# Eight-core four-layer kernel: the first slot's steps set between the mixer's tiles, the second layer's tail fetched slot by slot

## The chip, the cores and the metric

The kernel runs on the 8 cores of one Trainium2 chip. The metric is the device time of one execution in microseconds, which is that of the slowest core. Each pair of cores has one of the 4 sequences. Both cores of a pair compute all 512 tokens up to the last layer's keys and values, and each computes half of the queries of the last attention and writes half of the output (128 features by 256 tokens).

## What is computed

The reference is a chain of four blocks, each with a residual and a layer norm. What matters here is its first part:

```python
x = L0_attn_x                                   # [4, 512, 128]
x = layernorm(x + mixer(x))                     # u = x W_in + b_in; h_t = A h_(t-1) + u_t B; y = h C; y + x D
for i in range(6):                              # the second block; its sum with the input is normed at the end
    x = attn_layer(shift(x), Wqkv[i], q_scale[i], k_scale[i], Wo[i]) + x
    x = ffn_layer(shift(x), ln_g[i], ln_b[i], W1[i], b1[i], W2[i], b2[i]) + x
# then 16-head attention over 512 tokens with a soft clamp, and a gated feed-forward, each with residual and norm
```

`attn_layer` projects 128 features to queries, keys and values of 16 heads of 64, norms queries and keys per head, turns them by rotary tables with a scale, attends within windows of 32 tokens and the window before, and projects back with `Wo`. `shift` moves half of the features by one token.

## The kernel before, in words

**Tiles and slots.** Tokens are cut into 4 tiles of 128. One layer of the second block on one tile is a slot: slot `s` is layer `s // 4`, tile `s % 4`, 24 slots in all. Each engine runs a loop over `p` with an order written out by hand, in which `at(stage, p - k)` does a stage of slot `p - k`. So each pass holds the projections of slot `p`, scores of slot `p - 1`, weighing of `p - 2`, output and feed-forward of `p - 3`. Engines run their queues in order and meet by semaphores alone.

**The mixer, ahead of the loop.** PE multiplies by `W_in`, DVE scans, PE multiplies by `C` (L318, L321). Then comes a layer norm by tiles: DVE makes tile t's mix (`mixture`, L995), PE its mean (`m_mean`, L327), DVE subtracts and squares (`center`, L1000 and L1002), PE makes the variance (`m_var`, L332), ACT a logarithm and an exponential for the inverse root (`mixer_deviation`, L701 and L703), and DVE multiplies two halves of 64 partitions into `xa`, the second one moved by a token (`normalise`, L1009). Means share one PSUM bank and variances another, so the variance product of a tile waits for the logarithm of the tile before. POOL multiplies the same once more for a copy of the input (`keep_input`, L1309). DVE's `small` (L970 to L978) makes constants out of what the DMAs bring: a bf16 identity, the mask, the centering matrix, and factors for the last layers.

**Weights.** The projection weights of a layer are six chunks of 128 x 512 floats: 0 and 1 queries, 2 and 3 keys, 4 and 5 values. Each is split into a high and a low part of the fast fp32 kind: ACT copies the high part (`split_weights`, L714), POOL subtracts for the low part (L1315). For the first layer SP issues chunks 2, 3, 0, 1, then the identity, the mask and the rotary table, then the scales, then chunks 4 and 5. ACT and POOL split all six in the order 0 to 5, ahead of ACT's `mixer_deviation` of any tile and of POOL's `keep_input`.

**A slot's first steps.** ACT copies the high part of the input tile (`split_x`, L727), DVE subtracts for the low part (L1027), PE projects a chunk by three products (`project`, L347 to L349) in the order 2, 3, 0, 1, 4, 5. ACT squares query and key chunks (L732), DVE multiplies them by the slot's rotary table (`rotate`, L1035) and sums the squares by heads (L1041), and holds the sums off zero (`guard_norms`, L1046). POOL makes the slot's table (`rotary_table`, L1328), adds the sine parts (`add_sine`, L1335), and scales the heads (`scale_heads`, L1341) with inverse norms of ACT. PE transposes (`turn`, L355). The mask and identity are first used by PE in slot 0's scores; PE waits for three steps of `constants_done` between the mixer and the loop.

**The tail of a layer** is `Wo`, `W1` and `W2`, four pieces of 272 KB in one of two buffers (`tail_piece`, L237). Its first reader is `out_projection` (L415). Layer 0's tail is issued ahead of the loop, and layer 1's right behind the copies of zeros into the second value buffer (L259). Layers from 2 on are fetched in the slots. In the loop SP issues each slot's window copies of values (`window_values`, L271 to L275) and the weight chunks of the next layer (`next_weights`, L248: three in the first slot of a layer, three in the second).

Of the kernel before, what the change touches and what calls it, by code (L numbers as in the profile page):

```python
# [75 lines left out]
def program(nc, a, out):  # L76
    with ExitStack() as ctx:
# [112 lines left out]
        def at(stage, s, *args):  # L190

            if 0 <= s < SLOTS:
                stage(s, *args)

        def in_last(stage, s, *args):

            if SLOTS - TILES <= s < SLOTS:
                stage(s - (SLOTS - TILES), *args)
# [14 lines left out]
        with nc.Block() as block:  # L213
            @block.sync
            def _(sp):
                sp.dma_start(raw_x, a["x"]).then_inc(D["start"], 16)
                sp.dma_start(w_mix, a["w_mix"]).then_inc(D["start"], 16)
                sp.dma_start(cols[:, :], a["cols"]).then_inc(D["cols"], 16)

                def first_weights(*chunks):  # L220
                    for c in chunks:
                        part = slice(c * CHUNK, (c + 1) * CHUNK)
                        sp.dma_start(raw[:, part], a["wqkv"][0, :, part]).then_inc(wqkv_in[c], 16)

                first_weights(2, 3, 0, 1)
                sp.dma_start(ident[:, :], a["ident"]).then_inc(D["consts"], 16)
                sp.dma_start(mask_f, a["mask"]).then_inc(D["consts"], 16)
                sp.dma_start(rope[:, :, :, :], a["rope"]).then_inc(D["consts"], 16)

                def scales(i):  # L230
                    sp.dma_start(qks[:, i % 2, :, :], a["qks"][i:i + 1].to_broadcast([P, 4, E])).then_inc(qks_in[i % 2], 16)

                def tail_piece(i, k):

                    n = (TAIL if i < DEPTH else LAST) // TAIL_PIECES
                    src = a["tail"][i] if i < DEPTH else a["last"]
                    sp.dma_start(tail[:, i % 2, n * k:n * (k + 1)], src[:, n * k:n * (k + 1)]).then_inc(tail_in[i % 2] if i < DEPTH else D["last"], 16)  # L237

                def layer_tail(i):
                    for k in range(TAIL_PIECES):  # L240
                        tail_piece(i, k)

                def next_weights(i, c):

                    part = slice(c * CHUNK, (c + 1) * CHUNK)
                    sp.wait_ge(w_low[c], i + 1)
                    if i + 1 < DEPTH:
                        sp.dma_start(raw[:, part], a["wqkv"][i + 1, :, part]).then_inc(wqkv_in[c], 16)  # L248
                    else:
                        sp.dma_start(raw[:, part], a["wqkv1"][:, part]).then_inc(wqkv_in[c], 16)  # L250

                scales(0)
                first_weights(4, 5)
                layer_tail(0)
                scales(1)
                sp.wait_ge(S["set_up"], 10)
                for z in range(2):
                    rows, other = slice(E * z, E * z + E), slice((1 - z) * CHUNK, (2 - z) * CHUNK)
                    sp.dma_start(v_block[rows, 1, :, other], v_block[rows, 0, :, other]).then_inc(D["stored"], 16)  # L259
                layer_tail(1)  # L260

                def window_values(s):

                    t, dst = s % TILES, v_block[:, s % 2]
                    after(sp, weighed[1], s - 1)
                    for z in range(2):
                        part = slice(z * CHUNK, (z + 1) * CHUNK)
                        sp.wait_ge(v_kept[z], s + 1)
                        for w in range(WINDOWS):
                            if w:  # L270
                                sp.dma_start(dst[E * z:E * z + 2 * W, w, part], v[W * (w - 1):W * (w + 1), s % 2, part]).then_inc(v_in[s % 2], 16)  # L271
                            else:
                                if t:
                                    sp.dma_start(dst[E * z:E * z + W, w, part], v[P - W:P, (s - 1) % 2, part]).then_inc(v_in[s % 2], 16)
                                sp.dma_start(dst[E * z + W:E * z + 2 * W, w, part], v[0:W, s % 2, part]).then_inc(v_in[s % 2], 16)  # L275

                for s in range(SLOTS):
                    i, t = s // TILES, s % TILES
                    if t == 3 and i >= 1:

                        sp.wait_ge(S["out_done"], TILES * i)
                        if i + 1 < DEPTH:
                            scales(i + 1)
                        tail_piece(i + 1, 0)
                    if s == 1:
                        sp.wait_ge(D["stored"], 32)
                    window_values(s)
                    for c in ((2, 3, 0), (1, 4, 5), (), ())[t]:
                        next_weights(i, c)
                    if t == 3 and i >= 1:  # L290
                        for k in range(1, TAIL_PIECES - 1):
                            tail_piece(i + 1, k)
                    if t == 0 and i >= 2:
                        for k in range(TAIL_PIECES - 1, TAIL_PIECES):
                            tail_piece(i, k)
                for k in range(TAIL_PIECES - 1, TAIL_PIECES):
                    tail_piece(DEPTH, k)
                for h in range(2):
                    sp.wait_ge(S["c_normed"], 3 + h)
                    sp.dma_start(out[:, half_columns(1, h)], L["c_out"][:, half_columns(1, h)]).then_inc(D["stored"], 16)  # L300
                sp.wait_ge(D["stored"], 64)

            @block.tensor
            def _(pe):
                reader = {}

                def claim(name, semaphore, count):

                    if name in reader:
                        pe.wait_ge(*reader[name])  # L310
                    reader[name] = (semaphore, count)
                    return bank.get(name)
# [37 lines left out]

                def turn(s, c):
                    pe.wait_ge(scaled[c], s + 1)
                    g = claim(TURNS[c], kept[c], s + 1)
                    for k in range(4):
                        last = nc.tensor.transpose(g[:, k * P:(k + 1) * P], qk[:, c, k * P:(k + 1) * P], ident[:, :])  # L355
                    last.then_inc(turned[c], 1)
# [287 lines left out]


                mixer()
                pe.wait_ge(S["constants_done"], 3)
                for p in range(SLOTS + BEHIND):
                    at(out_projection, p - 3, 0)
                    at(out_projection, p - 3, 1)  # L650
# [36 lines left out]
            def _(act):  # L687
# [221 lines left out]
                    act.wait_ge(S["ln_var"], t + 1)  # L909
                    inverse_root(mixed[:, tile_of(t)], bank["f1"][:, 0:P], EPS_LN, (S["ln_logged"], t + 1), S["ln_rstd"])  # L910

                for c in range(6):
                    split_weights(0, c)
                act.wait_ge(S["set_up"], 9)
                for t in range(TILES):
                    mixer_deviation(t)
                for p in range(SLOTS + BEHIND):
                    at(keep_output, p - 3, 1)
                    at(keep_values, p - 1, 0)
                    at(keep_values, p - 1, 1)  # L920
                    at(exponents, p - 2)
                    at(split_x, p)
                    at(keep_turned, p - 1, 2)
                    at(keep_turned, p - 1, 3)
                    at(keep_probs, p - 2, 0)
# [33 lines left out]
            def _(dve):  # L959
# [8 lines left out]
                def small():  # L968
# [8 lines left out]
                    nc.vector.scalar_tensor_tensor(out=gamma[:, :], in0=g(0), scalar=1.0, in1=gamma[:, :], op0=ALU.add, op1=ALU.mult).then_inc(S["gamma_done"], 1)  # L977
                    nc.vector.tensor_scalar(rest[:, :], cols[:, COL_L1 + 1:COL_L1 + 3], -1.0, 1.0, ALU.mult, ALU.add).then_inc(S["gamma_done"], 1)  # L978

                def mixer():  # L980
                    dve.wait_ge(D["cols"], 16)
                    dve.wait_ge(S["decayed"], 1)
# [27 lines left out]

                    mixture(0)
                    mixture(1)
                    for t in range(TILES):
                        center(t)
                        if t == TILES - 1:
                            small()
                        if t + 2 < TILES:
                            mixture(t + 2)
                        if t > 1:
                            normalise(t - 2)  # L1020
                    normalise(TILES - 2)
                    normalise(TILES - 1)


                def split_x(s):
                    dve.wait_ge(S["split_high"], s + 1)
                    nc.vector.tensor_tensor(xs_low[:, s % 2, :], xa[:, tile_of(s % TILES)], xs_high[:, s % 2, :].bitcast(F32), ALU.subtract).then_inc(S["split_low"], 1)  # L1027

                def rotate(s, c):

# [224 lines left out]
                for p in range(SLOTS + BEHIND):  # L1255
# [2 lines left out]
                    in_last(key_mix, p - 4)  # L1258
                    at(add_attention, p - 3)
                    at(sum_squares, p - 1, 0)  # L1260
                    at(split_x, p)
                    at(sum_squares, p - 1, 1)
                    at(guard_norms, p - 1, 0)
                    at(sum_weights, p - 2)
# [28 lines left out]
            def _(pool):  # L1293
# [60 lines left out]
                        nc.gpsimd.tensor_tensor(sums1[:, pair % 2, :, :], before, weights1[:, u % 4, :, :], ALU.add).then_inc(S["sum_done"], 1)  # L1354

                set_up()
                for c in range(6):
                    split_weights(0, c)
                for t in range(TILES):
                    keep_input(t)  # L1360
                for p in range(SLOTS + BEHIND):
                    at(rotary_table, p)
                    at(add_sine, p - 1, 3)
                    split_next(p - 1, 0)
                    at(scale_heads, p - 1, 2)
# [90 lines left out]
```

## Time and profile before

| what | us |
|---|---|
| median of 3 runs | 539.49 |
| lowest, highest | 536.93, 542.1 |
| the profiled execution | 540.06 |
| its span on the slowest core, core 5 | 538.2 |
| spans of all cores | 530.1 to 538.2 |
| busy on core 5: PE, ACT, DVE, POOL | 486.3, 422.5, 418.1, 310.0 |

The span runs from the first to the last instruction of a core; the execution's time is a little longer than the longest span. Busy times are sums over a whole span, in which the start, the 24 slots and the last layers have different limits. In the rows below, a timeline row gives start, duration, engine, line, operation, the tile written and those read, and a count where like instructions in a row were merged; in brackets stands how long the engine was idle ahead of it and what ended the idle time.

### The profile page before, as it was taken

Reading aid. Unit: us, or ns where it says so; the run is one execution under the profiler, and the core shown is the slowest. Engines: PE = TensorE matmul, PEld = TensorE weight load, DVE = VectorE, ACT = ScalarE, POOL = GpSimd, SP = SyncE. Lnnn points to the kernel's source line nnn. Section 1 sums busy time; section 2 is a strip of 40 time slices with the busy share of each in tenths; the row PEclk is TensorE's granted clock in tenths of the full one; section 3 lists DMA queues with packets and bytes.
Section 4 is the critical chain, followed back from the end, with each engine's and each line's share of the span. In section 5 each row is a group of like instructions: output and inputs, shape, how many; then the busy total and the mean of one; then the engine's idle time right before and its main releaser. Section 6 shows DMA issues by size and latency. Waiting matters only on the chain. (4 is left out here: it accounts for less than half of the span.)

```text
span 538.2 us, 19042 instructions; the slowest of 8 cores (530.1 to 538.2 us)
## 1 busy us (share of the span) xinstructions
PE 486.3 (90%) x7480; PEld 404.7 (75%) x7480; DVE 418.1 (78%) x720; ACT 422.5 (79%) x910; POOL 310.0 (58%) x292
## 2 busy tenths in 40 slices
PE   4468899998999999999989998999999798969995
PEld 2346788997889898899978987888898777745554
DVE  3579899996999899999979998999899554443343
ACT  2345699885998889988878887998787676689995
POOL 5577597763878459766586764976655100006640
PEclk9989999998999999999989999999999999999999
DMA  8944312542345332444323543235431300000000
GB/s 172 242 137 118 111 41 71 131 85 93 74 123 149 89 106 68 114 149 130 84 63 100 150 98 104 69 104 150 121 99 46 92 2 2 0 1 1 1 2 11
DMA packets 28280, 47.09 MB, mean 87 GB/s; under 512 B 5152, under 2 KB 7072, under 8 KB 28192
## 3 DMA queue, kind: packets, MB, share of 16 engines
q1 hardware_dynamic: 28192, 45.87, 32.0%
q8 instruction: 61, 1.00, 0.8%
q14 instruction: 27, 0.22, 0.2%
HBM read 20.29 MB, written 0.13 MB: 38 GB/s over the span
## 5 line engine op out<-in xcount | busy, mean ns | idle before, releaser
L1341 POOL TENSOR_TENSOR qk<-qk,rnorm 128x512 f32<-128x512 f32 x96 | 98.4, 1044 | 103.4 <-ACT rnorm L741 103.4
L1335 POOL TENSOR_TENSOR qk<-products 128x512 f32<-128x512 f32 x96 | 122.0, 1281 | 14.3 <-DVE products L1035 14.2
L1035 DVE TENSOR_TENSOR products<-ps_gg,table 128x1024 f32<-128x1024 f32 x72 | 85.5, 1213 | 0.0
L690 ACT ACT_TABLE_LOAD x53 | 68.0, 1283 | 1.7 <-PEq L1450 0.7
L1354 POOL TENSOR_TENSOR v_block<-v_block 128x514 f32<-128x514 f32 x21 | 24.3, 1156 | 76.0 <-ACT v_block L865 74.8
L1041 DVE TENSOR_REDUCE norm<-square 128x8 f32<-128x512 f32 x96 | 65.0, 678 | 0.7
L1315 POOL TENSOR_TENSOR w_split<-raw,w_split 128x512 fp32r<-128x512 f32 x36 | 46.1, 1284 | 14.1 <-ACT w_split L714 14.1
L347 PE MATMUL ps_gg<-w_split,xs_high 128*128 128x512 f32 x96 | 43.3, 451 | 5.9 <-DVE products L1035 4.6
L732 ACT ACTIVATE square<-ps_gg 128x512 f32<-128x512 f32 x72 | 42.8, 594 | 7.2 <-PE ps_gg L349 7.1
L397 PE MATMUL ps_s<-v_block,pT 128*32 128x128 f32 x1536 | 47.1, 274 | 0.0
L415 PE MATMUL ps_f<-oT,tail 128*128 128x128 f32 x384 | 46.8, 275 | 0.0
L397 PEld LDWEIGHTS ps_s<-v_block,pT 128*32 128x32 f32 x1536 | 40.4, 110 | 8.4 <-issue 8.1
L375 PE MATMUL ps_s<-kT,qT 64*32 64x64 f32 x3072 | 37.7, 223 | 8.9 <-issue 8.9
L415 PEld LDWEIGHTS ps_f<-oT,tail 128*128 128x128 f32 x384 | 44.9, 192 | 0.1
L375 PEld LDWEIGHTS ps_s<-kT,qT 64*32 64x32 f32 x3072 | 36.1, 105 | 11.4 <-issue 9.9
L438 PE MATMUL ps_f<-f_x,tail 128*128 128x128 f32 (+3 forms) x288 | 42.1, 282 | 0.3 <-DVE f_x L1107 0.3
L438 PEld LDWEIGHTS ps_f<-f_x,tail 128*128 128x128 f32 (+1 forms) x288 | 35.6, 178 | 6.9 <-issue 4.6
L783 ACT ACTIVATE oT<-ps_gg 128x512 f32<-128x512 f32 x48 | 26.6, 593 | 17.1 <-PE ps_gg L405 17.1
L349 PE MATMUL ps_gg<-w_split,xs_low 128*128 128x512 f32 x96 | 38.5, 401 | 0.0
L348 PE MATMUL ps_gg<-w_split,xs_high 128*128 128x512 f32 x96 | 38.5, 401 | 0.0
L773 ACT ACTIVATE probs<-probs 128x1024 f32<-128x1024 f32 x24 | 25.4, 1057 | 16.0 <-DVE probs L1061 15.9
L1035 DVE TENSOR_TENSOR products<-ps_o,table 128x1024 f32<-128x1024 f32 x24 | 29.2, 1215 | 4.1 <-ACT square L732 4.1
(232 smaller groups left out, 1205.3 us busy)
## 6 DMA issues: line engine op xcount, KB each, us to landing
v_block<-v SPq DMA_DIRECT2D x144, 128.0 KB, 2.4
raw<-in_wqkv SPq DMA_DIRECT2D x42, 256.0 KB, 4.1
tail<-in_tail SPq DMA_DIRECT2D x24, 272.0 KB, 4.2
v_block<-v SPq DMA_DIRECT2D x84, 64.0 KB, 2.0
v_block<-v_block SPq DMA_DIRECT2D x2, 512.0 KB, 10.6
qks<-in_qks SPq DMA_DIRECT2D x6, 128.0 KB, 4.0
tail<-in_last SPq DMA_DIRECT2D x4, 176.0 KB, 2.7
rope<-in_rope SPq DMA_DIRECT2D x1, 512.0 KB, 7.8
```

The lines of the kernel that those rows point to most:

```text
L347: nc.tensor.matmul(g, xs_high[:, s % 2, :], weights(s, 0)[:, part], start=True, stop=False)
L375: last = nc.tensor.matmul(ps_s[W * w:W * w + W, z * CHUNK + E * pair:z * CHUNK + E * pair + 2 * W], qT[rows, pair, W * w:W * w + W], kT[ro ...
L397: last = nc.tensor.matmul(heads(ps_s[W * w:W * w + W, P * pair:P * pair + P]), pT[:, pair, W * w:W * w + W], values[:, w, pair, :, :], sta ...
L415: last = nc.tensor.matmul(bank["f0"][:, 0:P], wo[:, pair * C:(pair + 1) * C], oT[:, pair, :], start=(pair == 0), stop=(pair == PAIRS - 1))
L438: last = nc.tensor.matmul(f[0:size, j * HCOLS:j * HCOLS + n], w1[:, lo + j * P:lo + j * P + size], f_x[:, 0:n], start=True, stop=True, ski ...
L690: nc.scalar.preload_act_table_set(name)
L732: nc.scalar.activation(square[:, c, :], bank_of[c], ACT.Square).then_inc(squared[c], 1)
L1035: nc.vector.tensor_tensor(products[:, c, :, :].rearrange("p k (h e) -> p k h e", e=E), heads(bank_of[c]).unsqueeze(1).to_broadcast([P, 2, ...
L1041: nc.vector.tensor_reduce(norm2[:, s % 2, c, :], heads(square[:, c, :]), AX_X, ALU.add).then_inc(norm2_done[c // 2], 1)
L1315: nc.gpsimd.tensor_tensor(w_split[:, 1, part].bitcast(F32R), raw[:, part], w_split[:, 0, part], ALU.subtract).then_inc(w_low[c], 1)
L1335: nc.gpsimd.tensor_tensor(split(qk[:, c, :]), split(products[:, c, 0, :]), split(products[:, c, 1, :])[:, :, ::-1, :], ALU.add).then_inc(a ...
L1341: nc.gpsimd.tensor_tensor(part, part, rnorm[:, s % 2, c, :].unsqueeze(2).to_broadcast([P, 8, E]), ALU.mult).then_inc(scaled[c], 1)
```

## The change

It touches four engines' orders and SP's:

- ACT splits chunks 2, 3, 0, 1, then makes the deviations of tiles 0 and 1, slot 0's `split_x`, the deviations of tiles 2 and 3, and only then splits chunks 4 and 5. The loop's `split_x` leaves slot 0 out (`but_first`).
- POOL splits chunks 2, 3, 0, 1, makes slot 0's rotary table, then splits chunks 4 and 5, then copies the input.
- DVE norms tile 0 right after the third and fourth mix and makes slot 0's low part, ahead of the centering of tiles 2 and 3; `small` comes behind tile 1's norm.
- PE's wait for three steps of `constants_done` moves from the front of the loop to slot 0's `turn`.
- SP no longer issues layer 1's tail ahead of the loop; it issues one piece behind the window copies of each of slots 0 to 3.

```diff
+        def but_first(stage, s):
+
+            if 0 < s < SLOTS:
+                stage(s)
...
-                layer_tail(1)
...
                     window_values(s)
+                    if i == 0:
+                        tail_piece(1, s)
                     for c in ((2, 3, 0), (1, 4, 5), (), ())[t]:
                         next_weights(i, c)
...
                 def turn(s, c):
                     pe.wait_ge(scaled[c], s + 1)
+                    if s == 0:
+                        pe.wait_ge(S["constants_done"], 3)
...
                 mixer()
-                pe.wait_ge(S["constants_done"], 3)
...
-                for c in range(6):
+                for c in (2, 3, 0, 1):
                     split_weights(0, c)
                 act.wait_ge(S["set_up"], 9)
-                for t in range(TILES):
-                    mixer_deviation(t)
+                mixer_deviation(0)
+                mixer_deviation(1)
+                split_x(0)
+                mixer_deviation(2)
+                mixer_deviation(3)
+                split_weights(0, 4)
+                split_weights(0, 5)
...
-                    at(split_x, p)
+                    but_first(split_x, p)
...
                     mixture(0)
                     mixture(1)
-                    for t in range(TILES):
-                        center(t)
-                        if t == TILES - 1:
-                            small()
-                        if t + 2 < TILES:
-                            mixture(t + 2)
-                        if t > 1:
-                            normalise(t - 2)
-                    normalise(TILES - 2)
-                    normalise(TILES - 1)
+                    center(0)
+                    mixture(2)
+                    center(1)
+                    mixture(3)
+                    normalise(0)
+                    split_x(0)
+                    center(2)
+                    center(3)
+                    normalise(1)
+                    small()
+                    normalise(2)
+                    normalise(3)
...
                 set_up()
-                for c in range(6):
+                for c in (2, 3, 0, 1):
                     split_weights(0, c)
+                rotary_table(0)
+                split_weights(0, 4)
+                split_weights(0, 5)
                 for t in range(TILES):
                     keep_input(t)
                 for p in range(SLOTS + BEHIND):
-                    at(rotary_table, p)
+                    but_first(rotary_table, p)
```

DVE's `split_x` moves in front of its `mixer` in the text, and its loop takes `but_first` in the same way.

## Rows read from the trace of the kernel before

**Rows 1.** The cores: span and mean granted TensorE clock.

```profile
core 5: 538.2 us, clock 0.989
core 6: 530.1 us, clock 0.996
```

**Rows 2.** Stretches of core 5: start:end, length, each engine's busy time, granted clock, DMA.

```profile
24.60:62.00 37.40, 28.59 (x438) 21.27 (x439) 30.81 (x36) 19.37 (x42) 26.96 (x25) 0.95 0.46 127
62.00:460.00 398.00, 379.46 (x6574) 336.40 (x6573) 345.17 (x594) 328.87 (x691) 244.09 (x221) 0.99 0.34 93
```

**Rows 3.** Timeline of ACT on core 5, 9 to 41 us: start, duration, what.

```profile
16.36 1.34 ACT L714 ACTIVATE w_split<-raw 128x512 fp32r<-128x512 f32 x2 [4.76 <-DMA raw<-in_wqkv]
17.62 0.35 ACT L701 ACTIVATE probs<-ps_f,eps 128x128 f32<-128x128 f32 x1
...
26.26 0.60 ACT L732 ACTIVATE square<-ps_o 128x512 f32<-128x512 f32 x1 [3.65 <-PE ps_o L349]
...
35.35 0.30 ACT L727 ACTIVATE xs_high<-xa 128x128 fp32r<-128x128 f32 x1
```

**Rows 4.** Timeline of PE on core 5, 12 to 25 us.

```profile
12.71 0.80 PE L332 MATMUL ps_f<-probs,mean_w 128*128 128x128 f32 x2
...
18.11 0.77 PE L332 MATMUL ps_f<-probs,mean_w 128*128 128x128 f32 x2 [4.09 <-ACT probs L701]
...
24.60 0.77 PE L347 MATMUL ps_o<-w_split,xs_high 128*128 128x512 f32 x1 [2.93 <-issue]
```

**Rows 5.** Timeline of DVE on core 5, 9 to 41 us.

```profile
11.78 0.88 DVE L1002 TENSOR_TENSOR probs<-probs 128x128 f32<-128x128 f32 x1
...
13.86 0.33 DVE L995 SCALAR_TENSOR_TENSOR probs<-probs,carry,ps_gg 128x128 f32<-128x128 f32 x1
...
18.34 1.84 DVE L1009 TENSOR_TENSOR xa<-probs 64x128 f32<-64x128 f32 x2 [3.13 <-ACT probs L703]
...
20.53 0.29 DVE L1002 TENSOR_TENSOR probs<-probs 128x128 f32<-128x128 f32 x1
...
21.75 2.43 DVE L1009 TENSOR_TENSOR xa<-probs 64x128 f32<-64x128 f32 x6
24.21 0.29 DVE L1027 TENSOR_TENSOR xs_low<-xa,xs_high 128x128 fp32r<-128x128 f32 x1
26.89 1.23 DVE L1035 TENSOR_TENSOR products<-ps_o,table 128x1024 f32<-128x1024 f32 x1 [2.39 <-ACT square L732]
...
37.41 0.17 DVE L1046 TENSOR_SCALAR norm<-norm 128x16 f32<-128x16 f32 x1
```

**Rows 6.** Timeline of POOL on core 5, 9 to 41 us.

```profile
10.01 5.05 POOL L1315 TENSOR_TENSOR w_split<-raw,w_split 128x512 fp32r<-128x512 f32 x4 [5.05 <-ACT w_split L714]
17.07 2.49 POOL L1315 TENSOR_TENSOR w_split<-raw,w_split 128x512 fp32r<-128x512 f32 x2 [2.02 <-ACT w_split L714]
19.53 0.96 POOL L1309 TENSOR_TENSOR x_in<-probs 128x128 f32<-128x128 f32 x2
...
22.94 0.77 POOL L1328 TENSOR_TENSOR table<-rope,qks 128x256 f32<-128x256 f32 x1
28.19 1.26 POOL L1335 TENSOR_TENSOR qk<-products 128x512 f32<-128x512 f32 x1 [4.48 <-DVE products L1035]
...
32.12 2.04 POOL L1341 TENSOR_TENSOR qk<-qk,rnorm 128x512 f32<-128x512 f32 x2 [0.73 <-ACT rnorm L741]
```

**Rows 7.** Timeline of ACT on core 6, 28 to 66 us: slot 1's input split.

```profile
33.35 0.30 ACT L727 ACTIVATE xs_high<-xa 128x128 fp32r<-128x128 f32 x1
```

**Rows 8.** DMAs on core 5, issued from 5.3 to 5.8 us: KB, us to landing.

```profile
qks<-in_qks SPq DMA_DIRECT2D x1, 128.0 KB, 9.6
```

**Rows 9.** Timeline of SP on core 5, 55 to 100 us: slot 3's last window copies.

```profile
82.77 1.83 SPq L271 DMA_DIRECT2D v_block<-v  x3
```

**Rows 10.** Timeline of PE on core 5, 95 to 135 us.

```profile
126.12 0.43 PE L375 MATMUL ps_s<-kT,qT 64*32 64x64 f32 x24 [2.50 <-issue]
...
131.08 1.95 PE L415 MATMUL ps_f<-oT,tail 128*128 128x128 f32 x16
```

More of the change, by code:

```diff
@@ L978, in small, with split_x @@
                     nc.vector.tensor_scalar(rest[:, :], cols[:, COL_L1 + 1:COL_L1 + 3], -1.0, 1.0, ALU.mult, ALU.add).then_inc(S["gamma_done"], 1)
+                def split_x(s):
+                    dve.wait_ge(S["split_high"], s + 1)
+                    nc.vector.tensor_tensor(xs_low[:, s % 2, :], xa[:, tile_of(s % TILES)], xs_high[:, s % 2, :].bitcast(F32), ALU.subtract).then_inc(S["split_low"], 1)
                 def mixer():
@@ L1012, in mixer @@
                     mixture(1)
-                    for t in range(TILES):
-                        center(t)
-                        if t == TILES - 1:
-                            small()
-                        if t + 2 < TILES:
-                            mixture(t + 2)
-                        if t > 1:
-                            normalise(t - 2)
-                    normalise(TILES - 2)
-                    normalise(TILES - 1)
-                def split_x(s):
-                    dve.wait_ge(S["split_high"], s + 1)
-                    nc.vector.tensor_tensor(xs_low[:, s % 2, :], xa[:, tile_of(s % TILES)], xs_high[:, s % 2, :].bitcast(F32), ALU.subtract).then_inc(S["split_low"], 1)
+                    center(0)
[10 more added lines that the diff above has]
+                    normalise(3)
                 def rotate(s, c):
@@ L1260, in _ @@
                     at(sum_squares, p - 1, 0)
-                    at(split_x, p)
+                    but_first(split_x, p)
                     at(sum_squares, p - 1, 1)
```

## The prediction

> **What bounds the kernel now.** I read the cores first: core 5 ends last, with a span of 538.2 us, and core 6 first, at 530.1 [rows 1]. The profiled execution took 540.06 us, so 1.9 us lie around core 5's span; the median of the three runs shown is 539.49, 0.6 lower. I make the sum on core 5's span and take what it saves off 539.49. Then the table of stretches [rows 2]: from 62 to 460 us PE is busy 379 of 398 us, so that part can be moved in time but not shortened by this change. From 24.6 to 62 us it is busy 28.6 of 37.4: the first slots run through a chain over four engines. Ahead of 24.6 lies the mixer with its layer norm, which the change reorders. What a change of the start is worth is therefore how much earlier the chain of the first slots begins, and how much of that is left when slot 1 is under way.
>
> Next I read the queues of the four engines from 9 to 41 us. ACT stands idle for 4.76 us, until the data of weight chunks 4 and 5 have come, and splits them from 16.36 us; only then, at 17.62, comes the first logarithm of the mixer's layer norm [rows 3]. What that logarithm reads, PE's first variance product, was there at 12.71 + 0.80 = 13.51 us [rows 4]. So ACT's queue, and not the data, costs tile 0 about 4.1 us. A second cost is on DVE: the six half-tile products of tiles 1 to 3 (21.75 to 24.18) stand in front of slot 0's low part at 24.21, and the first projection starts at 24.60 [rows 4, 5].
>
> **Tile 0's own chain.** With the two splits gone from in front, the first logarithm starts at 13.55. From it to DVE's product is 18.34 - 17.62 = 0.72 us [rows 3, 5], so 14.27; DVE's last step ahead of that ends at 13.86 + 0.33 = 14.19. The product is two half-tile instructions that read two SBUF tiles, and POOL is then in its four splits (10.01 to 15.06, 1.26 each) [rows 6]. What that costs is seen at 11.78: a product lasted 0.88 us and ended at 12.66, 0.12 after POOL's second split ended at 12.53; the same kind lasts 0.29 at 20.53, with POOL idle [rows 5, 6]. So the first half ends at about 15.06 + 0.12. The change puts the rotary table (0.77 us) straight behind the splits on POOL; its scales, issued between 5.3 and 5.8 us, land 9.6 us later, about 15.0 to 15.4 [rows 8], so the second half may wait for it too: 15.83 + 0.12 = 15.95. Bounds for the pair: 0.58 us with no wait, 1.84 as at 18.34; I take 1.68, since POOL's queue looks as it does there.
>
> ACT meanwhile makes tile 1's deviation: PE's product comes 0.49 after the logarithm before it (18.11 - 17.62), lasts 0.77, and 0.72 more follow, 15.5 us. Then the high part (0.30, about 16.3) and DVE's low part (0.29, about 16.6) [rows 3 to 5].
>
> **What is late next: PE's queue.** Slot 0's first projection stands behind the mixer's last mean product and its last two variance products, and these need DVE's centering of tiles 2 and 3, which now stands behind slot 0's low part. Centering is two steps of 0.29: subtract at 16.6 to 16.9, mean product to 17.8, subtract and square to 18.45; tile 2's variance product ends near 18.25, its logarithm near 18.65, tile 3's variance product runs from 18.8 [rows 4, 5]. The first projection starts at about 19.5 instead of 24.60: a gain of 5.1. PE's wait for the three constants goes to slot 0's first transposes; DVE's small steps (0.93 us, from 20.82 to 21.75 so far) come right behind tile 1's norm, near 19 to 20, and the transposes need POOL's scaling, which is worked out below to come after 28. It costs nothing.
>
> **What the moved steps cost.** ACT: tile 3's deviation ends near 20.3, the two splits take it to 21.5 (1.34 for two). The first square would be ready 26.26 - 24.60 = 1.66 after the projection starts, at 21.2, so it waits 0.3 and runs to 22.1 [rows 3]. DVE: tile 3's second half product falls where POOL begins split 4; if it loses, it ends at 22.35. So the first rotation starts at about 22.4 instead of 26.89: a gain of 4.5 [rows 5].
>
> POOL is what I take to decide. Its splits of chunks 4 and 5 and its four input steps used to be over before slot 0 needed it. Now they begin at 21.0: 2.49 for the splits and four times 0.48, to 25.4. The first sine step, whose input is there at 22.4 + 1.23 = 23.6, starts at 25.4 instead of 28.19: only 2.8 earlier. From there POOL has work without a pause: 1.26 sine, 0.77 table, 1.26 sine, 2.04 scaling of two, 2.52 for the sines of the queries [rows 6], 7.85 in all, to 33.3. In the kernel before it waited for ACT within this stretch, so it catches up. DVE's guard of the query norms waits for that last sine step and ends 0.12 after it, at 33.4, instead of 37.41 + 0.17 = 37.58 [rows 5]. All of slot 1 hangs on that. Gain: 4.2 us. The ends for POOL's block are the two rivals A and B below: it is hidden, and the projection's 5.1 is left, or it holds DVE up as well, and 1.4 is left. I take the value between them because it comes from POOL's own rows, step by step.
>
> **The second layer's tail.** Four issues leave SP's queue ahead of the loop, and one is added behind the window copies of each of slots 0 to 3. They have no wait of their own, so SP goes on at once to the weights and the next slot's copies. The last one is issued behind the row that ends at 82.77 + 1.83 = 84.6 us, and its first reader on PE starts at 131.08 [rows 9, 10], so 46 us of cover hide it; they don't touch the path at the start either, since the weights are queued ahead. Cost and gain nothing; if the cover were gone, PE would wait at 131.
>
> **The sum.** 540.06 - 4.2 = 535.9 for the profiled execution, 539.49 - 4.2 = 535.3 for the median. That a lead of the start is kept shows core 6, whose weights came sooner: its slot 1 splits its input at 33.35 us against 35.35 on core 5 [rows 3, 7], and it ends earlier too, by more than that 2.0.
>
> **Rivals.** (A) POOL's block is hidden: DVE slips in between POOL's steps, POOL catches up sooner, and the projection's 5.1 stays: 534.4. For it: the sine and scaling steps are wanted by PE's transposes only behind the projections of slot 0. Against: DVE's guard waits for them as worked out.
>
> (B) The port keeps DVE out during the whole block. Tile 3's half product then ends only when POOL does, 25.4, the rotation starts at 25.5 instead of 26.89, and 1.4 is left: 538.1. Against it: at 11.78 DVE waited for one of POOL's steps and not for the four [rows 5, 6]. The Trainium skill, page "SBUF — State Buffer", section "SBUF: two separate sides", has the port pair that the two share as a lock which whoever starts first holds for the whole instruction, the other blocking fully; by that rule this is what speaks against setting POOL's six steps beside DVE's. The trace agrees for one instruction (0.88 us for 0.29) and shows the port given up between two.
>
> (C) The change does what it says, but something at a fixed time, a landing of weights or zeros, takes the lead back in the first slots: 539.5. Against: core 6's lead grew.
>
> (D) Slower. PE has pauses that end in no wait the profile can name, such as 2.50 us at 126.12 inside a slot's scores [rows 10], just when a stretch of weight loads ends; I read it as code that comes late behind data. Four more loads of 272 KB in slots 0 to 3 could each put such a pause where there was none. It decides from 4.2 / 2.5, two pauses, on; with all four, 4 x 2.5 - 4.2 = 5.8 slower: 545.3. Against it: three weight chunks of 256 KB each are loaded in slots 0 and 1 as it is, and the first slots' chain leaves PE idle 8.8 of 37.4 us [rows 2], in which part of a pause would vanish.
>
> **How the numbers follow.** Forecast, gain 3.2 to 5.2 around 4.2, 534.3 to 536.3: 0.60. A 0.15, B 0.11, C 0.06, D 0.08. A measurement of this kernel can tell about 1% from no change, here 5.4 us, so the likeliest result lies under that bound. Faster by over 1% needs 534.1 or less: half of A, and the fifth of the forecast's cases in which runs that scatter from 536.93 to 542.1 fall kindly, 0.08 + 0.13 = 0.21. Slower by over 1% is half of D, 0.04. The rest is 0.75. The range reaches from a gain of 7.5 (A with the same scatter) to C: 532.0 to 539.5.
>
> **What would show it.** Right: the first logarithm near 13.6 us, slot 0's first projection near 19.5, POOL without a pause from about 21 to 33, the first sine step near 25.4, slot 1's input split near 31 instead of 35.35, and the rest shifted by 4 to 5 us, with the tail's last piece landed long before its first reader. Wrong: a first projection later than 21, a half-tile product of DVE over 2 us (B), a lead at slot 1 that is gone at slot 3 (C), new unnamed pauses of PE in slots 0 to 3 (D).

## The result and the profile after

The changed kernel takes 536.34 us (median) and the kernel before 540.06 in the same comparison: a ratio of 0.9936, with a 95% interval of 0.9916 to 0.9957. That is 540.06 x 0.0064 = 3.5 us less (2.3 to 4.5), inside what the prediction took for no change that can be told. Medians here and below are over all executions, among them a few in a slower state of the chip, which the ratios leave out. The profiled execution took 536.08 us. The cores first, for [rows 1]; core 5, the slowest before, lost 5.8 us of span, and core 4 ends last now:

```profile
core 4: 534.2 us, clock 0.984
core 5: 532.4 us, clock 0.984
core 6: 527.6 us, clock 0.986
```

The stretches of core 5, for [rows 2] (same columns). In the first, PE is busy 1.9 us longer in the same 37.4 us: the work stands earlier (466 matmul instructions for 438), and part of it runs at a lower clock (0.91 for 0.95 in the mean). The granted clock is 0.50, the 1.2 GHz level, from 30.2 to 37.0 us, behind idle times of PE of 1.58 and 2.18 us; before, it was so from 34.6 to 38.0, behind 1.77 and 2.06. In the second stretch PE is as full as before:

```profile
24.60:62.00 37.40, 30.50 (x466) 23.82 (x467) 30.91 (x41) 21.02 (x47) 27.80 (x27) 0.91 0.49 130
62.00:460.00 398.00, 380.85 (x6580) 337.55 (x6579) 346.39 (x597) 330.10 (x698) 243.81 (x220) 0.99 0.34 93
```

Timeline of ACT on core 5, for [rows 3]. The first logarithm starts at 14.33 instead of 17.62, the splits of chunks 4 and 5 stand at 20.38 behind the last deviation, and slot 1's high part at 30.40 instead of 35.35:

```profile
14.33 0.37 ACT L707 ACTIVATE probs<-ps_f,eps 128x128 f32<-128x128 f32 x1 [3.59 <-PE ps_f L337]
...
20.38 1.14 ACT L720 ACTIVATE w_split<-raw 128x512 fp32r<-128x512 f32 x2
21.42 0.57 ACT L738 ACTIVATE square<-ps_o 128x512 f32<-128x512 f32 x1
...
29.91 0.60 ACT L765 ACTIVATE v<-ps_gg 128x512 f32<-128x512 f32 x1 [2.38 <-PE ps_gg L354]
30.40 0.30 ACT L733 ACTIVATE xs_high<-xa 128x128 fp32r<-128x128 f32 x1
```

PE on core 5, for [rows 4]: slot 0's first projection starts at 19.38 instead of 24.60, with no wait in front of it. Its last value projection, at 28.94, waits for DVE's rotations.

```profile
19.38 0.77 PE L352 MATMUL ps_o<-w_split,xs_high 128*128 128x512 f32 x1
...
28.94 0.47 PE L352 MATMUL ps_gg<-w_split,xs_high 128*128 128x512 f32 x1 [2.18 <-DVE products L1048]
```

DVE on core 5, for [rows 5]. The pair of half-tile products of tile 0 takes 0.61 (1.84 before; 1.02 to 1.12 on three other cores after), those of tiles 2 and 3 are 1.24 for four and over as POOL begins its splits at 21.07, and the first rotation starts at 22.03 instead of 26.89:

```profile
15.07 0.61 DVE L1024 TENSOR_TENSOR xa<-probs 64x128 f32<-64x128 f32 x2 [0.65 <-ACT probs L709]
...
19.95 1.24 DVE L1024 TENSOR_TENSOR xa<-probs 64x128 f32<-64x128 f32 x4
22.03 1.22 DVE L1048 TENSOR_TENSOR products<-ps_o,table 128x1024 f32<-128x1024 f32 x1 [0.84 <-ACT square L738]
...
26.45 2.34 DVE L1048 TENSOR_TENSOR products<-ps_gg,table 128x1024 f32<-128x1024 f32 x2
...
32.42 0.54 DVE L1059 TENSOR_SCALAR norm<-norm 128x16 f32<-128x16 f32 x1
```

POOL on core 5, for [rows 6]. Its first four splits start at 8.02 instead of 10.01 and end at 13.23; from 21.07 to 32.92 it has no pause, and its first sine step starts at 25.21 instead of 28.19.

```profile
8.02 5.21 POOL L1328 TENSOR_TENSOR w_split<-raw,w_split 128x512 fp32r<-128x512 f32 x4 [3.06 <-ACT w_split L720]
15.58 0.72 POOL L1341 TENSOR_TENSOR table<-rope,qks 128x256 f32<-128x256 f32 x1 [2.35 <-DMA qks<-in_qks]
21.07 2.53 POOL L1328 TENSOR_TENSOR w_split<-raw,w_split 128x512 fp32r<-128x512 f32 x2 [4.77 <-ACT w_split L720]
23.56 1.69 POOL L1322 TENSOR_TENSOR x_in<-probs 128x128 f32<-128x128 f32 x4
25.21 1.29 POOL L1348 TENSOR_TENSOR qk<-products 128x512 f32<-128x512 f32 x1
...
30.37 2.55 POOL L1348 TENSOR_TENSOR qk<-products 128x512 f32<-128x512 f32 x2
```

The earlier start of the splits is the change's doing as well. SP loads the chunks in the order 2, 3, 0, 1; ACT used to split them from chunk 0 on, the third to be issued, and now takes them as they land (ACT on core 5, ahead of the rows above):

```profile
7.32 0.63 ACT L720 ACTIVATE w_split<-raw 128x512 fp32r<-128x512 f32 x1 [1.95 <-DMA raw<-in_wqkv]
8.35 0.63 ACT L720 ACTIVATE w_split<-raw 128x512 fp32r<-128x512 f32 x1 [0.41 <-DMA raw<-in_wqkv]
```

Before, the four stood together at 9.30. POOL's first split starts at 7.9 instead of 9.9 us in the median over the cores; in the start alone it is 8.0, in the tail alone (both below) 10.1.

One core of one execution can mislead, so I also read the same starts from the timelines of all eight cores; the numbers are medians over them, "slot n" being ACT's high part of slot n's input:

| start, us | before | after | lead |
|---|---|---|---|
| first logarithm | 18.02 | 14.11 | 3.9 |
| first projection | 24.76 | 19.18 | 5.6 |
| slot 1 | 35.46 | 30.58 | 4.9 |
| slot 2 | 49.34 | 44.25 | 5.1 |
| slot 3 | 63.26 | 59.22 | 4.0 |
| slot 12 | 211.08 | 206.94 | 4.1 |
| slot 23 | 394.39 | 389.71 | 4.7 |

About 1 us of the lead goes between slots 2 and 3. There PE stops ahead of the last value projection of the slot, in a wait that no semaphore ends ("issue"). In the kernel before, the largest such pause there, median over the cores, was 0.78 us; after, 1.33 (0.93 to 2.03). PE on core 4 after:

```profile
54.31 0.39 PE L354 MATMUL ps_o<-w_split,xs_low 128*128 128x512 f32 x1
56.73 0.39 PE L352 MATMUL ps_gg<-w_split,xs_high 128*128 128x512 f32 x1 [2.03 <-issue]
```

What stands ahead of it on SP, same core: a 272 KB piece of the tail, then the three weight chunks of 256 KB.

```profile
46.83 1.54 SPq L242 DMA_DIRECT2D tail<-in_tail  x1
48.41 1.38 SPq L253 DMA_DIRECT2D raw<-in_wqkv  x3
```

And the DMA queues of core 4 in the 0.2 us from 54.3: a single packet of the instruction queue (columns: packets, MB, share). PE resumes 2.4 us after the packet starts.

```profile
q8 instruction: 1, 0.02, 29.6%
```

This is the rule and not one case. Later than 30 us, the thirteen traces of this study hold 618 such pauses of over 0.5 us on their 104 cores; ahead of 617 of them a packet of this queue ends 1.2 to 1.6 us before PE goes on.

### The profile page after: what moved, and what is told of

The parts are those of the page before. It is cut to its first block, busy times and chain, and to the rows that moved or that the text cites. A ratio compares the mean times of both kernels' runs of the same rounds, so it can differ in the third digit from the quotient of the medians.

```text
span 534.2 us, 19042 instructions; the slowest of 8 cores (525.1 to 534.2 us)
## 1 busy us (share of the span) xinstructions
PE 489.1 (92%) x7480; PEld 407.9 (76%) x7480; DVE 415.3 (78%) x720; ACT 422.8 (79%) x910; POOL 309.8 (58%) x292
## 4 chain that ended last, share of the span: by engine, by line
PE 72%; DVE 12%; issue 8%; ACT 7%; DMA 1%; DVEq 0%; SPq 0%; ACTq 0%
PE ps_f L422 7%; PE ps_s L404 7%; PE ps_f L445 6%; DVE products L1048 4%; PE ps_s L382 4%; PE ps_gg L412 4%; PE ps_gg L352 4%; PE ps_gg L354 3%; PE ps_gg L353 3%; PE ps_o L362 3%; PE ps_f L458 3%; PE ps_gg L362 3%; PE ps_gg L392 3%; DVE norm L1054 2%; PE ps_s L530 2%
## 5 line engine op out<-in xcount | busy, mean ns | idle before, releaser
L422 PE MATMUL ps_f<-oT,tail 128*128 128x128 f32 x384 | 48.3, 280 | 0.0
L422 PEld LDWEIGHTS ps_f<-oT,tail 128*128 128x128 f32 x384 | 46.2, 197 | 0.1
L779 ACT ACTIVATE probs<-probs 128x1024 f32<-128x1024 f32 x24 | 25.4, 1057 | 15.8 <-DVE probs L1074 15.8
L1220 DVE RECIPROCAL kT<-ps_f 128x257 f32<-128x257 f32 x7 | 12.4, 1769 | 26.0 <-PE ps_f L550 26.0
```

What stands on the lines that cost most here:

```text
L422: last = nc.tensor.matmul(bank["f0"][:, 0:P], wo[:, pair * C:(pair + 1) * C], oT[:, pair, :], start=(pair == 0), stop=(pair == PAIRS - 1))
```

## The experiments

All are timed against the kernel before on the same chip; a diff is against the changed kernel, except for the tail alone, whose diff is against the kernel before. "Pause" is the largest idle time of PE put down to issue ahead of slot 2's last value projection, median over the eight cores; slots are starts as in the table above.

**The two halves apart.** The start alone: `layer_tail(1)` goes back ahead of the loop.

```diff
+                layer_tail(1)
...
-                    if i == 0:
-                        tail_piece(1, s)
```

> The start's reordering without the tail's: layer 1's tail is issued ahead of the loop as before. Theory: the reordering makes the whole gain, and the tail's pieces in slots 0 to 3 cost some of it by a longer pause of PE in front of slot 2's last value projection (median over the cores 1.3 us after the change, 0.8 before). So first projection near 19.2 us, slot 1's input split near 30.6, that pause back near 0.8, slot 3's input split near 58.6 instead of 59.2 (median of the cores), time 0.992 of before. Rival (the tail's move is free or helps): pause as after the change, slot 3's split at 59.2 or later, time 0.994 or more.

Measured: 535.92 us, ratio 0.9933 (0.991 to 0.9956). First projection 18.98, slot 1 at 30.48, slot 3 at 58.61; pause 0.79. The new start makes the whole gain, and without the slots' tail pieces the pause is that of the kernel before.

The tail alone: the kernel before, with one tail piece behind the window copies of each of slots 0 to 3 and none ahead of the loop.

```diff
-                layer_tail(1)
...
+                    if i == 0:
+                        tail_piece(1, s)
```

> The kernel before with only the tail's pieces moved into slots 0 to 3. Theory: no gain; the pause of PE in front of slot 2's last value projection grows from 0.8 to about 1.3 us, time 1.000 to 1.002. Rival (loads of the tail ahead of the loop slowed the start): first projection earlier than 24.76 us, time under 0.998.

Measured: 541.89 us, 1.0022 (0.999 to 1.0054). Slots 1 and 2 as before (35.51, 49.22), slot 3 at 65.02, 1.8 later than before; pause 1.89. So the tail's half gains nothing and costs the first slots 1 to 2 us. In the kernel's time this can't be told from nothing. On core 1 the packet of the instruction queue falls between 60.3 and 60.5 us, and PE resumes 2.4 us after its start, as after the change:

```profile
62.84 0.40 PE L347 MATMUL ps_gg<-w_split,xs_high 128*128 128x512 f32 x1 [2.53 <-issue]
```

**More of the same, and less.** Four tail pieces ahead of slot 1's weight chunks in place of one, to show whether the pause grows with what stands ahead:

```diff
-                    if i == 0:
-                        tail_piece(1, s)
+                    if s == 1:
+                        layer_tail(1)
```

> The changed kernel with all four pieces of layer 1's tail issued in slot 1, ahead of that slot's three weight chunks. Theory: PE's pause in front of slot 2's last value projection ends about 2.4 us after one packet of the instruction queue has moved, and that packet comes behind the loads of slot 1. Three more pieces (816 KB at the 250 to 310 GB/s seen there) put it off by some 3 us: pause of 3.5 to 4.5 us instead of 1.3, slot 3's input split near 62 instead of 59.2 (medians of the cores), time 0.998 to 1.001 of before. Rival (the pause does not depend on how much is loaded): pause 1.3, split 59.2, time 0.9936.

Measured: 540.59 us, 1.0029 (1.0006 to 1.0051), which is slower than before although the new start is in it. Slot 2 still has its lead (44.23), slot 3 has 1.5 us of it (61.73); pause 3.52 (3.12 to 3.95). There are also pauses of 1.3 to 1.8 us near 75 us in all cores. SP and PE on core 4, in two views:

```profile
47.13 3.30 SPq L242 DMA_DIRECT2D tail<-in_tail  x4
50.48 1.38 SPq L253 DMA_DIRECT2D raw<-in_wqkv  x3
```

```profile
54.62 0.40 PE L354 MATMUL ps_o<-w_split,xs_low 128*128 128x512 f32 x1
58.93 0.58 PE L352 MATMUL ps_gg<-w_split,xs_high 128*128 128x512 f32 x1 [3.92 <-issue]
```

The packet comes between 56.5 and 56.8 here, some 2 us later than after the change, and PE goes on 2.2 us later (58.93 for 56.73). Rival D's mechanism is real, and its price goes with the dose. The study's other traces fit: the median pause is 1.3 to 2.3 us in the six with one piece ahead of slot 1's weights, and 0.7 to 0.9 in the five with the weights alone.

The other way: the pieces in slots 2 and 3, two each, where no weights are queued (run twice, the second time beside the changed kernel itself).

```diff
-                    if i == 0:
-                        tail_piece(1, s)
+                    if s in (2, 3):
+                        tail_piece(1, 2 * s - 4)
+                        tail_piece(1, 2 * s - 3)
```

> The changed kernel with layer 1's tail issued in slots 2 and 3, two pieces each, where no weight chunks are issued. If the pause in front of slot 2's last value projection comes from loads standing in front of code, it shrinks below 1.0 us (the weights of slot 1 are issued as early as if no piece stood ahead), and slot 3's input split comes at about 58.7; a pause may grow later, in slot 3 or 4. Time 0.993 of before or a little less. Rival (the pause has nothing to do with the piece): still 1.3 us and 59.2.

Measured: 534.18 us, 0.9906 (0.9883 to 0.9929); slot 3 at 58.61, pause 0.66.

And with the first layer's chunks 1, 4 and 5 taken out of slot 1 as well, into slot 2 (diff to the one just shown):

```diff
-                    for c in ((2, 3, 0), (1, 4, 5), (), ())[t]:
+                    for c in ((2, 3, 0), (1, 4, 5), (), ())[t] if i else ((2, 3, 0), (), (1, 4, 5), ())[t]:
```

> The changed kernel with layer 1's tail in slots 2 and 3, and with the three weight chunks of slot 1 issued in slot 2, for the first layer alone. If loads in front of the code packet make the pause of PE ahead of slot 2's last value projection, it is gone (under 0.6 us on all cores) and slot 3's input split comes near 58.0 (58.6 with the tail's move alone); a new pause may come with slot 2's loads. Time about 0.990 of before. Rival: the pause stays at 0.7 us or more.

Measured: 536.19 us, 0.9948 (0.9925 to 0.9972). The pause at slot 2 is gone (median 0.1, 0.66 on one core), slot 3 at 57.98. But the time, for which 0.990 was expected, is no better than that of the changed kernel: on four of the eight cores a pause of 2.1 to 3.5 us stands in slot 3's scores instead (1.2 on a fifth), and by slot 8 the start is at 141.41, as after the change. PE on core 4:

```profile
67.70 1.29 PE L383 MATMUL ps_s<-kT,qT 64*32 64x64 f32 x105
72.45 0.65 PE L383 MATMUL ps_s<-kT,qT 64*32 64x64 f32 x23 [3.46 <-issue]
```

Again one packet of the instruction queue starts between 70.0 and 70.3, and PE goes on 2.3 us later. Moving the loads moved the pause to the next place where they meet PE's need of code.

**POOL's block.** The four input steps ahead of the splits of chunks 4 and 5, so that POOL is done with its block sooner:

```diff
                 rotary_table(0)
-                split_weights(0, 4)
-                split_weights(0, 5)
                 for t in range(TILES):
                     keep_input(t)
+                split_weights(0, 4)
+                split_weights(0, 5)
```

> The changed kernel with POOL's four copies of the input ahead of its last two weight splits, in time in which it waits. If POOL's block decides when slot 1 begins, as predicted, POOL is done 1.7 us sooner: first sine step at about 23.6 us instead of 25.2, slot 1's input split 1 to 1.7 earlier than 30.6, and time 0.990 to 0.992 of before. If the block is hidden (rival A), slot 1's split stays at 30.6 and the time at 0.9936.

Measured: 535.82 us, 0.9937 (0.9913 to 0.9961). The expectation missed. POOL is indeed sooner (first sine step 23.47 for 25.21 on core 5), but slot 1 starts 0.6 us later (31.16), 0.3 of which is there at the first projection already (19.47). POOL and DVE on core 5:

```profile
20.66 2.62 POOL L1328 TENSOR_TENSOR w_split<-raw,w_split 128x512 fp32r<-128x512 f32 x2
23.47 1.26 POOL L1348 TENSOR_TENSOR qk<-products 128x512 f32<-128x512 f32 x1 [0.19 <-DVE products L1048]
```

```profile
19.77 2.36 DVE L1024 TENSOR_TENSOR xa<-probs 64x128 f32<-64x128 f32 x4
22.17 1.23 DVE L1048 TENSOR_TENSOR products<-ps_o,table 128x1024 f32<-128x1024 f32 x1
```

The half-tile products now fall beside POOL's steps: 2.36 us for four on all eight cores, 1.24 on all eight after the change. The rotation then starts at 22.17 although the projection came 0.4 earlier (18.95). From the rotation on DVE's chain has the same length as after the change. So an earlier POOL gains nothing here, and DVE's chain decides slot 1.

A longer block: four more products of the same kind ahead of the input steps, written to tiles that are idle at that time.

```diff
+                for t, spare_tile in enumerate((a_mix, a_cent, a_sq, a_rstd)):
+                    pool.wait_ge(S["ln_rstd"], t + 1)
+                    nc.gpsimd.tensor_tensor(spare_tile[:, :], drive[:, tile_of(t)], mixed[:, tile_of(t)], ALU.mult)
                 for t in range(TILES):
                     keep_input(t)
```

> The changed kernel with POOL's four input copies done twice (the extra ones into idle tiles), so that its block is 1.7 us longer. Taking 1.7 us out of the block did not make slot 1 earlier. If the block is level with the chain through DVE, so that it decides when it grows, slot 1's input split comes near 31.8 instead of 30.6 (median of the cores); if it still has room of 1.7 us, the split stays under 31.

Measured in a single execution: 537.55 us. The block has grown by 27.06 - 25.21 = 1.85 us on core 5. Slot 1's high part is not later (30.13), so for slot 1's start POOL had all of that to spare. Slot 2 is 1.4 us later (45.67 for 44.25), so there it had some 0.4: an estimate from two traces, and PE's mean clock from 24 to 48 us is lower in this one too (0.72 to 0.86 on the eight cores, for 0.86 to 1.00). In three of the eight cores something else shows, here DVE and POOL on core 5:

```profile
30.50 4.35 DVE L993 TENSOR_TENSOR xs_low<-xa,xs_high 128x128 fp32r<-128x128 f32 x1 [1.36 <-ACT xs_high L733]
```

```profile
30.20 2.05 POOL L1354 TENSOR_TENSOR qk<-qk,rnorm 128x512 f32<-128x512 f32 x2
32.20 2.50 POOL L1348 TENSOR_TENSOR qk<-products 128x512 f32<-128x512 f32 x2
```

DVE's low part, 0.29 us by itself, lasts until all four of POOL's steps are over (30.50 + 4.35 = 34.85; POOL ends at 34.70). On the other five cores it takes 0.68 to 1.22, as on core 0 (DVE):

```profile
30.40 0.89 DVE L993 TENSOR_TENSOR xs_low<-xa,xs_high 128x128 fp32r<-128x128 f32 x1 [1.35 <-ACT xs_high L733]
```

Slot 2 starts at 46.7 to 47.4 on the three, at 45.1 to 45.7 on the five. Rival B's mechanism, DVE kept out over several of POOL's steps, does occur.

**Without slot 0's steps between the tiles.** Slot 0's split goes behind all four norms on ACT and DVE; the two weight splits stay last.

```diff
                 mixer_deviation(1)
-                split_x(0)
                 mixer_deviation(2)
                 mixer_deviation(3)
+                split_x(0)
                 split_weights(0, 4)
...
                     mixture(3)
-                    normalise(0)
-                    split_x(0)
                     center(2)
+                    normalise(0)
                     center(3)
-                    normalise(1)
                     small()
+                    normalise(1)
                     normalise(2)
                     normalise(3)
+                    split_x(0)
```

> The changed kernel with slot 0's split behind the norms of all four tiles again, on ACT and on DVE, and chunks 4 and 5 still split last. It separates ACT's order from DVE's. Theory: ACT's order alone gives about 4 us at the first projection (near 20.6 instead of 24.76 before and 19.2 after), and at slot 1's input split about as much as the whole change (30.6 to 31.2), since the two weight splits and POOL's steps come earlier here. Rival (DVE's order makes half of the gain or more): first projection at 22 or later, slot 1's split at 32.5 or later.

Measured: 536.75 us, 0.9958 (0.9936 to 0.998). First projection 19.71, slot 1 at 30.88. So 24.76 - 19.71 = 5.05 of the 5.6 us at the projection, and 4.58 of the 4.9 at slot 1, come without setting slot 0's steps between the tiles. What is left of the new start in this kernel is, in the main, the order of the weight splits. ACT on core 5 shows why it costs so little: the high part starts at 18.84, and the weights are split behind it.

```profile
18.84 0.29 ACT L733 ACTIVATE xs_high<-xa 128x128 fp32r<-128x128 f32 x1
19.05 1.13 ACT L720 ACTIVATE w_split<-raw 128x512 fp32r<-128x512 f32 x2
```

**The tail where nothing is queued, beside the changed kernel.** Three kernels on one chip: the changed kernel again, the one with pieces in slots 2 and 3 again, and all four pieces in slot 3.

```diff
-                    if i == 0:
-                        tail_piece(1, s)
+                    if s == 3:
+                        layer_tail(1)
```

> The changed kernel once more, unaltered, as the yardstick beside the next two: pause ahead of slot 2's last value projection near 1.3 us, slot 3's input split near 59.2 (medians of the cores), time 0.994 of before.

> Layer 1's tail in slots 2 and 3 once more. If its 0.9906 was more than scatter, it comes out under 0.993 again and under the yardstick; by the traces it should be 0.6 us (0.1%) ahead of the changed kernel, which these rounds can hardly tell. Pause near 0.7 us, slot 3's split near 58.6.

> The changed kernel with all four pieces of layer 1's tail issued in slot 3, behind its window copies: no piece in front of the code packet near 54 us, and none in front of the one of slot 3's scores near 70 us. Theory: pause near 0.7 us, none over 1 us at 70 to 75 us, slot 3's input split near 58.6 and slot 8's under 140.5; time as with slots 2 and 3 or 0.1% less. Rival (pieces so late hold up window copies or their reader): a new wait ahead of PE's output projection of slot 4, near 123 us.

| kernel | us | ratio, interval | pause | slot 2 | slot 3 | slot 8 |
|---|---|---|---|---|---|---|
| changed kernel | 535.66 | 0.9938, 0.9913 to 0.9963 | 1.89 | 44.35 | 59.55 | 141.58 |
| pieces in slots 2, 3 | 536.03 | 0.9946, 0.9919 to 0.9972 | 0.92 | 44.58 | 58.58 | 140.47 |
| all pieces in slot 3 | 534.24 | 0.9902, 0.9873 to 0.9931 | 0.66 | 44.00 | 58.06 | 139.92 |

The 0.9906 of slots 2 and 3 was not repeated. In the traces both versions win back 1 to 1.5 us at slot 3, and with all pieces in slot 3 slot 8 is 1.7 earlier. In time the last one has the lowest ratio of the study and is 1.4 us under the changed kernel on the same chip; but their intervals overlap, so that this much is not settled. The tail is still in time there: its first reader starts without a wait on all cores, here on core 5.

```profile
122.36 1.95 PE L422 MATMUL ps_f<-oT,tail 128*128 128x128 f32 x16
```

## Why the prediction came out as it did

The forecast was a gain of 4.2 us; 3.5 was measured, inside its 3.2 to 5.2. Two of its steps were wrong, with errors of opposite signs, and one term was mis-sized; that the sum came so close is luck.

- **ACT's order**: right. The first logarithm was put at 13.55 and came at 14.33 on core 5 (14.11 median): it waits for PE's variance product, as worked out, and that ended at 14.23 where it had ended at 13.51. In this trace the mixer's first mix is 0.5 us later (10.66 for 10.16), and DVE's square of tile 0 takes 1.09 us (0.88 before).
- **Tile 0's products**: mis-sized. The pair was taken at 1.68 us (bounds 0.58 to 1.84) and took 0.61 on core 5, so it met none of POOL's work there. The prediction took POOL's four splits from the trace of before (10.01 to 15.06) and overlooked that the diff also sets the order of the splits to that of the loads: they were over at 13.23 on core 5, and the table came at 15.58. Late logarithm and fast pair nearly cancel: the low part ended at 16.58 + 0.29 = 16.9, put at 16.6.
- **First projection**: right, 19.38 for 19.5. The wait behind tiles 2 and 3 in PE's queue is there as described.
- **Rotation**: 22.03 for 22.4. The half-tile products did not lose to POOL; they were done as it began.
- **POOL decides**: its times were right (first sine step 25.21 for 25.4, end 32.92 for 33.3), the conclusion was not. The text let all of slot 1 hang on DVE's guard; but slot 1's high part starts at 30.40, and the guard at 32.42. The prediction's own rows had the same order, 35.35 ahead of 37.41. What slot 1 waits for is DVE's chain of rotations: 26.45 + 2.34 = 28.79, then PE's last value projection, ACT's copy of it, the high part. From the first rotation to the end of this pair it took 33.68 - 26.89 = 6.79 us before and 28.79 - 22.03 = 6.76 after. So the rotation's lead, 4.86 on core 5, is kept whole (4.95 at slot 1). The block that ended sooner gained nothing, and the lengthened one left slot 1's start where it was and cost slot 2 1.4 of its 1.85: POOL's block is hidden at slot 1, and just hidden at slot 2. For slot 1 that is nearer to rival A's case than to the forecast's, 4.9 instead of 4.2.
- **Tail: "cost and gain nothing"**: wrong. It looked for the tail's readers, and these are served. What the pieces delay is PE's code, behind slot 1's weights: 0.5 to 1.1 us of pause more in the two traces of the changed kernel, and a slot 3 that starts 0.6 to 0.9 later than with the start alone (59.22 and 59.55 for 58.61). The start alone keeps 4.65 us of its lead there, the changed kernel 4.0 and 3.7. It is rival D in small: one pause that grew, where D had four new ones of 2.5. With the start alone and the tail alone, with four pieces ahead of the weights and with none, the pause was 0.79, 1.89, 3.52 and 0.66: the dose is shown. That the instruction packet is what PE waits for rests on its time alone, but on that in 617 of 618 pauses.

So 0.7 too little at slot 1 and up to 1.0 too much behind slot 2 left the sum close. One support of the sum does not hold: it took core 6, first at slot 1 and first to end, to show that a lead is kept. After the change core 4 is first at slot 1 (29.60) and last to end (534.2), with pauses of 2.03 and 1.81 us on its way. On rival C: nothing at a fixed time took the lead back; what went, went in the main to that pause. On B: it did not happen in the changed kernel. The rule cited from the Trainium skill (page "SBUF — State Buffer", section "SBUF: two separate sides") is borne out for one instruction (1.06 us for 0.29 in DVE's low part of slot 1, from 30.73, beside POOL's sine step that starts at 30.37). Where POOL's steps follow each other closely the pair can be given up after one of them or only after the last: the 0.68 to 1.22 and the 3.56 to 4.35 us of the lengthened block.

The Trainium skill (page "Runtime: NRT & Kernel Launch", section "Instruction fetch mechanics") says of crossing into the next block of code that its cost is mostly hidden. Most places here agree: of 61 packets in a span, 4 to 8 go with an unnamed pause of over 0.5 us on each core of the kernels before and after, later than 30 us. A few differ: up to 3.95 us of idle PE at one such place, the more the more data stood in front.

What remains open: the traces are one execution each, and slots 12 to 23 scatter by 2 us between two traces of the same kernel (slot 23 at 389.71 and 391.56 after the change). How much of the 1 us lost at slot 3 reaches the end is therefore bounded only by the times: 0.4 us between changed kernel and start alone, from two comparisons, and 1.4 to the version with all pieces in slot 3.

## What to carry to other kernels

When several queues run side by side at the start, follow each candidate to the instruction that really waits for it: a block that is busy without a pause is not the bound if the next slot's first step doesn't wait for it. Read every line of the diff for what it sets earlier, the order of loops too: rows of before stop holding there. And a load is not free because its reader is far off: ask what else is queued behind it, PE's code included, and put large loads that have time into a stretch where no other load is waiting. And see which part of a change pays: here 4.6 of the 4.9 us at slot 1 came without the finer interleaving.

## What was not expected of the hardware

PE's pauses without a named wait go with single packets of one instruction queue (1.00 MB in 61 packets over the span, 16 KB each), and PE went on 1.2 to 1.6 us after such a packet had ended. On core 4 that packet appeared once the loads queued ahead were nearly through: after the change it started at 54.36 us, when the DMAs' rate had fallen from 293 GB/s (51 to 52 us) to 41 (53 to 54); with four 272 KB pieces in front it was still 332 then, fell to 129 (55.5 to 56.5), and the packet started at 56.66. So a pause of 0.8 us became 3.5. And a DVE instruction of 0.29 us with two SBUF inputs took 3.56 to 4.35 us on three cores and 0.68 to 1.22 on five, in the same execution of the same program, beside the same steps of POOL.
